# Attention plus channel mixing on eight cores: the last batch's softmax denominators on TensorE, statistics at another place, and a first exponential ahead of each branch

## The edit

The head sums of the last batch are made by TensorE: 32 matmuls with the identity as weights add the eight head blocks of four steps in two PSUM banks, and `log_den` reads PSUM for this batch. VectorE's `sum1` and `sum23` are left out there. The statistics of tiles "H", 0 and 1 stand between `sum1` and the second stage, and their aggregates and biases between the second and the third stage, of batches 66 to 70. The loads of these tiles are issued one step earlier. Some transposes use other banks, the second tile's statistics (`pre_stat(2)`) stand ahead of the last scalings, and the order of contexts and transposes in the drain is changed. One exponential of a 128x1 tile is the first ScalarE instruction of each branch form.

```diff
+    def stats_aggr(slot, tb, prev_use):          # bn_aggr, +eps, pow: split from stats_end
...
     def ahead_dma(n):
-        if n == NIT - 25:
+        if n == NIT - 26:
             for t in ("H", 0, 1):
                 load_tile(t)
...
-    def ahead_stat(n):
-        if n % 4 != 2 or n < NIT - 22:
+    def ahead_stat(b, step):
+        i = b - (NB - 6)
+        if i < 0 or i > 4:
             return
-        i = (n - NIT + 22) // 4
-        t = ("H", 0, 1)[i // 2]
-        if i % 2 == 0:
-            stats_half(x1[xslot[t]], order[t], 0, [xl_tok[t]])
-            if i:
-                nbias_op(("H", 0)[i // 2 - 1])
+        t = ("H", 0, 0, 1, 1)[i]
+        if step == 0:
+            for h in ((0, 1), (0,), (1,), (0,), (1,))[i]:
+                ahead_half[t] = stats_half(x1[xslot[t]], order[t], h, [xl_tok[t]])
+        elif i in (0, 2, 4):
+            aggr2[t], rstd2[t] = stats_aggr(order[t], ahead_half[t], None)
         else:
-            aggr2[t], rstd2[t] = stats_end(x1[xslot[t]], order[t], None)
+            nbias_op({1: "H", 3: 0}[i])
...
         def sum23(b):
             t1 = ("v", P.count["v"])
+            ahead_stat(b, 0)
             t2 = P.op("vector", [t1], ...)
+            ahead_stat(b, 1)
             den_tok[b] = P.op("vector", [t2, r_tok.get(b - 2)], ...)
...
+        def last_sum():
+            def part(n, hf):
+                q, o = n - (NIT - 4), (n - (NIT - 4)) // 2 * 512 + n % 2 * W
+                src = eg[(n // 2) % ring]
+                def pe(e):
+                    r = None
+                    for g in range(hf * 4, hf * 4 + 4):
+                        r = e.matmul(ps[:, o:o + W], ident[:],
+                                     src[:, (n % 2) * GW + g * W:(n % 2) * GW + (g + 1) * W],
+                                     start=(q % 2 == 0 and g == 0), stop=(q % 2 == 1 and g == 7))
+                    return r
+                return P.op("tensor", [e_act[NIT - 1, 0], e_act[n, hf]], pe)
+            for n in range(NIT - 4, NIT):
+                for hf in range(2):
+                    den_tok[NB - 1] = part(n, hf)
+
         def log_den(b):
-            ln_tok[b] = P.op("scalar", [den_tok[b]], lambda e: e.activation(
-                den[b % 2][:], den[b % 2][:], AF.Ln))
+            src = den[b % 2][:] if b < NB - 1 else psap(0, [[512, 2], [1, 2 * W]])
+            ln_tok[b] = P.op("scalar", [den_tok[b], r_tok.get(b - 2)], lambda e: e.activation(
+                den[b % 2][:], src, AF.Ln))
...
+        P.op("scalar", [], lambda e: e.activation(kmx[:, 0:1], mhalf[:, 0:1], AF.Exp))
         load_q(0)
...
-            if j == 1 and n < NIT:
+            if j == 1 and b < NB - 1:
                 sum1(b, 0)
...
-            if n < NIT:
-                ahead_stat(n)
-            if j == 3 and n < NIT:
+            if j == 3 and b < NB - 1:
                 sum1(b, 1)
                 sum23(b)
...
         context(0)
+        last_sum()
         pre_tr("H")
-        context(1)
         pre_tr(0)
-        first_prev()
-        x_part(0)
         log_den(NB - 1)
         recip(NB - 1)
+        pre_stat(2)
         scale(NB - 1, 0)
         scale(NB - 1, 1)
+        first_prev()
         norm_act(1)
+        x_part(0)
         prev_part(0)
-        context(2)
-        context(3)
+        for i in range(1, 5):
+            context(i)
+        tr_free[0] = run["ln"][NB - 1]
         pre_tr(1)
-        context(4)
         x_part(1)
         prev_part(1)
...
         mix(0, 24)
-        pre_stat(2)
```

More of the change, by code:

```diff
@@ L261, in stats_end @@
     def stats_end(src, slot, prev_use):
-        tb = stats_half(src, slot, 1, [])
+        return stats_aggr(slot, stats_half(src, slot, 1, []), prev_use)
+    def stats_aggr(slot, tb, prev_use):
         ta = P.op("vector", [tb, prev_use], lambda e: e.bn_aggr(
@@ L568, in ahead_dma @@
             load_wf(1, wrT, run["c_pe"][8 * 32 + 15, 1])
-    def ahead_stat(n):
-        if n % 4 != 2 or n < NIT - 22:
+    ahead_half = {}
+    def ahead_stat(b, step):
+        i = b - (NB - 6)
+        if i < 0 or i > 4:
             return
-        i = (n - NIT + 22) // 4
-        t = ("H", 0, 1)[i // 2]
-        if i % 2 == 0:
-            stats_half(x1[xslot[t]], order[t], 0, [xl_tok[t]])
-            if i:
-                nbias_op(("H", 0)[i // 2 - 1])
+        t = ("H", 0, 0, 1, 1)[i]
[4 more added lines that the diff above has]
+            aggr2[t], rstd2[t] = stats_aggr(order[t], ahead_half[t], None)
         else:
-            aggr2[t], rstd2[t] = stats_end(x1[xslot[t]], order[t], None)
+            nbias_op({1: "H", 3: 0}[i])
     def attention(safe):
@@ L800, in attention @@
                 norm_act(0)
-                run["end"] = (log_den, recip, scale)
-            if j == 1 and n < NIT:
+                run["end"] = (last_sum, log_den, recip, scale)
+                run["ln"] = ln_tok
+            if j == 1 and b < NB - 1:
                 sum1(b, 0)
@@ L808, in attention @@
                 scale(b - 1, 0)
-            if n < NIT:
-                ahead_stat(n)
-            if j == 3 and n < NIT:
+            if j == 3 and b < NB - 1:
                 sum1(b, 1)
                 sum23(b)
-                if n == NIT - 1:
-                    nbias_op(1)
+            if n == NIT - 1:
+                nbias_op(1)
             if j == 3 and 1 <= b < NB:
@@ L827, in channel_mix, with tr_bank @@
         tr_free = {}
+        def tr_bank(t):
+            return {"H": 3, 0: 2, 1: 0}.get(t, order[t] % 2)
         def pre_tr(t):
             i = order[t]
-            tb = 2 if t == 1 else i % 2
+            tb = tr_bank(t)
             def pe(e):
@@ L848, in first_prev @@
             ev_tok["H"] = P.op("scalar", [tx_tok["H"]], lambda e: e.activation(
-                ap(pT[0], 0, [[256, 8]]), ap_bf16_cols(0, 0), AF.Identity, scale=cvec[:, 32:33]))
+                ap(pT[0], 0, [[256, 8]]), ap_bf16_cols(3, 0), AF.Identity, scale=cvec[:, 32:33]))
         def x_part(t):
-            tb, c, tt = (2 if t == 1 else order[t] % 2), t // 2, t % 2
+            tb, c, tt = tr_bank(t), t // 2, t % 2
             P.op("scalar", [tx_tok[t], mix_tok.get(c - 2)], lambda e: e.activation(
@@ L895, in k_u @@
         def k_u(c, dj):
-            b, cp = (2, 3, 0, 1)[dj % 4] if c == 0 else ffn_bank(), c % 2
+            b, cp = (3, 2, 1, 0)[dj % 4] if c == 0 else ffn_bank(), c % 2
             def pe(e):
@@ L910, in k_u_first @@
         def k_u_first():
-            banks = (2, 3, 0, 1)
+            banks = (3, 2, 1, 0)
             for cj in range(8):
@@ L976, in channel_mix @@
         last = NSL - 1
-        log_den, recip, scale = run["end"]
+        last_sum, log_den, recip, scale = run["end"]
         context(0)
+        last_sum()
         pre_tr("H")
-        context(1)
         pre_tr(0)
-        first_prev()
-        x_part(0)
         log_den(NB - 1)
         recip(NB - 1)
+        pre_stat(2)
         scale(NB - 1, 0)
         scale(NB - 1, 1)
+        first_prev()
         norm_act(1)
+        x_part(0)
         prev_part(0)
-        context(2)
-        context(3)
+        for i in range(1, 5):
+            context(i)
+        tr_free[0] = run["ln"][NB - 1]
         pre_tr(1)
-        context(4)
         x_part(1)
@@ L1002, in channel_mix @@
         mix(0, 24)
-        pre_stat(2)
         load_wf(2, wvT, c_pe[8 * 32 + 23, 1])
-        fbank[0], fbank[1], fbank[2], fbank[3] = ev_tok["H"], ev_tok[0], ev_tok[1], e_last
+        fbank[3], fbank[2], fbank[1], fbank[0] = ev_tok["H"], ev_tok[0], run["ln"][NB - 1], ev_tok[1]
         k_u_first()
```

## What the kernel has to compute

```python
def reference(x, Wq, bq, Wk, bk, Wv, bv, W_r, W_k, W_v, mu_r, mu_k):   # x: 4 x 4096 x 1024 f32
    h = layernorm(x)
    q, k, v = ((h @ W + b).reshape(4, 4096, 8, 128) for W, b in ((Wq, bq), (Wk, bk), (Wv, bv)))
    s = einsum("bngh,bmgh->bnmg", q, k) / 32
    p = softmax(s, axis=-1)              # over the 8 heads g, for each pair (n, m)
    x = x + einsum("bnmg,bmgh->bngh", p, v).reshape(4, 4096, 1024)
    h = layernorm(x)
    prev = h shifted by one row, first row 0
    xr, xk = mu_r * h + (1 - mu_r) * prev, mu_k * h + (1 - mu_k) * prev
    return x + sigmoid(xr @ W_r.T) * (square(relu(xk @ W_k.T)) @ W_v.T)
```

## Where the time went without the edit

| | |
|---|---|
| median of 3 runs | 1135.11 us (1134.56 to 1135.31) |
| profiled execution, its own time | 1136.23 us |
| its span on the slowest core | 1134.7 us (cores: 1128.3 to 1134.7) |
| TensorE matmul busy | 992.2 us, 87% |
| VectorE busy | 906.4 us, 80% |
| ScalarE busy | 841.5 us, 74% |
| granted TensorE clock, mean of a core | 0.990 to 0.997 |
| chain that ended last | PE 63%, ACT 20%, issue 8%, DVE 6% |

### One profiled run, no edit

One profiled execution on the slowest core, in us unless ns is written; L12 is line 12 of the kernel. 1 busy time (PEld: TensorE's weight loads), 2 busy tenths in 40 slices (PEclk: granted clock), 3 DMA queues, 4 the chain that ended last, 5 costly groups with the idle time before them and its releaser, 6 DMA issues.

```text
span 1134.7 us, 20319 instructions; the slowest of 8 cores (1128.3 to 1134.7 us)
## 1 busy us (share of the span) xinstructions
PE 992.2 (87%) x7290; PEld 668.0 (59%) x7290; DVE 906.4 (80%) x936; ACT 841.5 (74%) x1112; POOL 78.8 (7%) x144
## 2 busy tenths in 40 slices
PE   4799999999998888788887888878888887999998
PEld 2444444444466666676666667666676666656654
DVE  5614755456479999999999999999999999768755
ACT  2581132223289999999999999999999998765652
POOL 2200001011000000000000000000000010110000
PEclk9899999989999999999999999999999999999999
DMA  8772324553011222212222122221320454434411
GB/s 255 232 259 66 104 84 101 114 128 72 1 50 20 60 43 51 46 27 69 43 60 36 28 60 44 68 34 21 68 44 2 123 174 161 111 110 118 124 57 76
DMA packets 65364, 94.82 MB, mean 84 GB/s; under 512 B 46172, under 2 KB 46300, under 8 KB 64096
## 3 DMA queue, kind: packets, MB, share of 16 engines
q1 hardware_dynamic: 61904, 78.80, 24.0%
q0 software_dynamic: 3360, 14.70, 8.2%
HBM read 70.40 MB, written 36.73 MB: 94 GB/s over the span
## 4 chain that ended last, share of the span: by engine, by line
PE 63%; ACT 20%; issue 8%; DVE 6%; DMA 1%; SPq 1%; ACTq 0%; POOL 0%; DVEq 0%; POOLq 0%
PE ps L367 22%; PE ps L630 14%; PE ps L695 10%; ACT eg L644 9%; PE ps L936 5%; ACT den L674 5%; ACT rr L678 5%; PE ps L901 5%; PE ps L950 5%; DVE cx L726 2%; DMA xs<-x 1%; DVE d L658 1%; ACT cx L710 1%; PE ps L600 1%; DVE eg L684 1%
## 5 line engine op out<-in xcount | busy, mean ns | idle before, releaser
L644 ACT ACTIVATE eg<-ps 128x912 bf16<-128x912 f32 x576 | 508.7, 933 | 7.1 <-PE ps L630 7.0
L695 PE MATMUL ps<-eg,vN 128*128 128x228 bf16 x2304 | 314.3, 261 | 65.7 <-DVE eg L684 61.4
L630 PE MATMUL ps<-qsl,kT 128*128 128x228 bf16 x2304 | 319.4, 260 | 44.5 <-ACT eg L644 43.7
L684 DVE TENSOR_TENSOR eg<-eg,rr 128x3648 bf16<-128x3648 bf16 x144 | 295.8, 2055 | 3.0 <-ACT rr L678 1.4
L695 PEld LDWEIGHTS ps<-eg,vN 128*128 128x128 bf16 x2304 | 219.1, 97 | 85.7 <-issue 80.5
L630 PEld LDWEIGHTS ps<-qsl,kT 128*128 128x128 bf16 x2304 | 193.4, 96 | 124.6 <-issue 101.5
L658 DVE TENSOR_TENSOR d<-eg 128x1824 bf16<-128x1824 bf16 x144 | 158.6, 1102 | 0.0
L367 PE MATMUL ps<-xnT,wk 128*128 128x512 bf16 x480 | 109.5, 388 | 1.4 <-ACT xnT L310 1.3
L323 ACT ACTIVATE kT<-ps,cvecsb 128x512 bf16<-128x512 f32 x64 | 43.8, 690 | 76.9 <-PE ps L367 68.8
L367 PE MATMUL ps<-wv,xnT 128*128 128x512 bf16 x448 | 98.0, 379 | 1.9 <-ACT wv L232 1.9
L329 ACT ACTIVATE qst<-ps,cvecsb 128x512 bf16<-128x512 f32 (+1 forms) x40 | 24.1, 605 | 97.5 <-PE ps L367 69.2
(11 more groups left out here) (77 smaller groups left out, 800.9 us busy)
## 6 DMA issues: line engine op xcount, KB each, us to landing
xt<-x SPq DMA_DIRECT2D x26, 512.0 KB, 5.2
x<-x1d SPq DMA_DIRECT2D x17, 512.0 KB, 6.3
x1d<-x SPq DMA_DIRECT2D x9, 912.0 KB, 6.9
x1d<-cx POOLq DMA_DIRECT2D x18, 456.0 KB, 7.1
out<-x SPq DMA_DIRECT2D x15, 512.0 KB, 3.1
qd<-qst SPq DMA_DIRECT2D x5, 1024.0 KB, 5.7
kst<-wk SPq DMA_DIRECT2D x16, 256.0 KB, 14.6
kst<-wq SPq DMA_DIRECT2D x8, 512.0 KB, 16.0
```

What stands on the lines that cost most here:

```text
L630: r = e.matmul(ps[:, (g // 2) * 512 + (g % 2) * W:(g // 2) * 512 + (g % 2) * W + W], kT[:, k * D + g * 128:k * D + g * 128 + 128], qsl[sl ...
L644: e_act[n, hf] = P.op("scalar", [tok, free], lambda e: e.activation(dst, src, AF.Exp, scale=1.0 / 32.0))
L684: u_tok[q] = P.op("vector", [r_tok[b]], lambda e: e.tensor_tensor(dst, dst, ap(rr[b % 2], h * 2 * W, [[W, 2], [0, 8], [1, W]]), op=OP.mult))
L695: r = e.matmul(ps[:, o:o + W], vN[:, k * D + g * 128:k * D + g * 128 + 128], src[:, (n % 2) * GW + g * W:(n % 2) * GW + (g + 1) * W], star ...
```

## On the chip

About level: a run takes 0.2% less time than it did.

The changed kernel takes 1133.17 us (lowest 1132.48) against 1135.41 us before (lowest 1134.56): 2.2 us less, a ratio of 0.998 with a 95% interval of 0.9971 to 0.9989. In some executions a few of the cores are granted a lower clock and the time is 1 to 10% longer; without these, as in the ratios and in all times of the experiments, it is 1132.97 us against 1135.35 us, 2.4 us less. The profiled execution took 1133.37 us, its span on the slowest core (core 0) is 1131.8 us.

What follows compares the result with a forecast made beforehand. VectorE was taken to pace the last six score batches, then a relay to the K matmuls, with TensorE nearly gapless behind; 0.5 + 2.1 + 0 = 2.6 us off 1135.1, forecast 1132.6 us, 8 in 10 between 1130.9 and 1134.8.

Steps and rivals of the forecast that it cites:

- the same relay: End of scores to first K matmuls: last head sums on VectorE, logarithm and exponential on ScalarE, scaling, contexts, mixing.
- The total: Whole kernel: 0.5 + 2.1 = 2.6 us off 1135.1, or 1132.5; with hand-over losses 1132.6 us.
- The statistics between head sums: Last score batches, VectorE: about twelve 0.1 us gaps filled, 1.2 us, less about 0.7 us before the last denominators; net 0.5 us.
- The last batch: Head sums as 32 identity products on TensorE, about 3.5 us; last reciprocal starts near 950.5, 2.2 us earlier.
- From the reciprocal to the K matmuls: First K matmuls, at 960.96, wait for ScalarE's copies and mixing and move by nearly as much, 2.1 us.
- The early table load: Start of attention: 1.28 us load moved ahead, but ScalarE waits there for TensorE's V projection until 311.46; counted 0.
- The rival that ends slower: Drain: 32 products and transposes delay contexts and mixing 3.5 us, saving only 1 us: 1137.6; slower by over 0.2%: 0.08.

## Afterwards

### Why the prediction was right in its total and wrong in its terms

**The main cause.** The gain comes from the layer-norm statistics of the first tiles of the second part, which now stand between the dependent head sums of batches 66 to 70 and no longer in the last batch. With this part alone (and the tiles' loads one step earlier) the kernel took 1133.19 us against 1136.17 us (ratio 0.9971, 0.9959 to 0.9983); the whole change gave 0.998. Moving the last head sums to TensorE with the new order of the drain, alone, gave 1134.38 us (0.9985). Statistics and sums together, without the tiny exponential, gave 0.997 (0.996 to 0.998): the sums add little to the statistics, since both shorten the same relay. In stages, first scores to end in the mean of the cores: 826.4 us before, 823.9 with the statistics alone, 824.7 with the sums alone, 823.2 and 823.7 in two profiles with both, 825.0 with the tiny exponential on top. The tiny exponential alone cost 1.1 us by this measure; an estimate from these numbers is that the statistics with it would gain 2.5 - 1.1 = 1.4 us, which is all that the whole change gained.

**The total, forecast at 1132.6 us with 2.6 us gained.** Measured were 1133.17 us and 2.2 us. It came out near because one term was too small, one too large, and one had the wrong sign: that these errors cancel is luck.

**The statistics between head sums, forecast at 0.5 us.** The reciprocal of a batch is ScalarE's exp(-log) of its denominators, counted from 0 to 71; from reciprocal 65 to 70 it got 1.45 us shorter. The forecast took 0.1 us for each of twelve filled gaps, less 0.7 us for one half-tile statistic with its aggregate, which were said to come before the last denominators now instead of behind them. The order of the kernel before says otherwise: they stood before the last head sums there too, on VectorE of core 0

```profile
941.54 0.69 DVE L255 BATCH_NORM_STATS2 bn<-x 128x6 f32<-128x512 f32 x1
942.33 0.21 DVE L263 BATCH_NORM_AGGREGATE mv<-bn 128x2 f32<-128x12 f32 x1
942.46 1.08 DVE L658 TENSOR_TENSOR d<-eg 128x1824 bf16<-128x1824 bf16 x1
943.64 1.11 DVE L664 TENSOR_TENSOR d<-d 128x1824 bf16<-128x1824 bf16 x1
944.86 1.11 DVE L667 TENSOR_TENSOR den<-d 128x912 f32<-128x912 bf16 x1
```

so that this work was moved and not added: it cost in batch 66 and came off the last batch. The filled gaps came out about as forecast: batch 68 went from 9.06 us to 8.80 us (start of the denominators of one batch to the start of the next), 0.26 us for two gaps, and batches 67 and 69, which had a half statistic and an aggregate in front of the first head sum, from 9.30 us to 8.80 us. In batch 70 the last head sum waits 0.34 us behind the aggregate, and nothing is gained (9.06 us before, 9.15 us after). Of the gain of two gaps, most is in the first: an independent step starts 0.08 us before the end of the step in front of it, a dependent one 0.10 us after. The extra work of batch 66 cost 0.40 us in place of 0.7. Where the clock of TensorE did not fall in this stretch, with the statistics at their old place (one core of a kernel with a tiny copy added), it took 46.11 us, and 45.33 us with them moved: 0.78 us are the order of the steps.

What the forecast left out is the clock, the other 0.67 us. In the kernel before, seven cores had it halved between 912 and 921 us or near 930 us and again near 950 us, core 6 once. On its core 7 (windows view, the busy time of PE, PEld, DVE, ACT and POOL, then the granted clock, the DMA share and GB/s):

```profile
913.20:917.20 4.00, 2.01 (x21) 1.57 (x19) 4.00 (x4) 3.34 (x5) 0.31 (x1) 1.00 0.89 257
917.20:920.90 3.70, 3.69 (x23) 2.68 (x21) 3.70 (x5) 2.77 (x4) 0.00 (x0) 0.54 1.05 409
```

and in its timeline ScalarE then waits for scores and, one batch later, VectorE for the reciprocal:

```profile
920.52 3.69 ACT L644 ACTIVATE eg<-ps 128x912 bf16<-128x912 f32 x4 [0.59 <-PE ps L630]
...
926.83 2.06 DVE L684 TENSOR_TENSOR eg<-eg,rr 128x3648 bf16<-128x3648 bf16 x1 [0.49 <-ACT rr L678]
```

The batch with a half statistic and an aggregate took 9.30 us where the clock stayed full and 9.88 us here, with the same work. TensorE had been busy for 2.01 of 4.00 us before the clock fell; it had waited 1.99 us for a scaling on VectorE, which comes 0.5 us sooner with the statistics moved. The kernel before, then the changed kernel, core 7 of each:

```profile
916.40 0.55 PE L695 MATMUL ps<-eg,vN 128*128 128x228 bf16 x4 [1.99 <-DVE eg L684]
```

```profile
915.77 0.55 PE L721 MATMUL ps<-eg,vN 128*128 128x228 bf16 x4 [1.49 <-DVE eg L710]
```

With the statistics moved, 1.49 us is TensorE's longest wait between reciprocals 65 and 70, and no core had its clock halved there in any of four profiles, 32 cores. With the statistics at their old place, four profiles too, every core waited 1.99 us and 31 of 32 had it halved. That the shorter wait is what keeps the clock up is not shown by a run of its own.

A VectorE step that waits for the step before it costs time here, 0.10 + 0.08 us more than one that doesn't wait. The Trainium skill, page "VectorE: DVE Perf Modes", section "The DRAIN you can't avoid", has it that a semaphore after each of eight copies cost nothing extra; this trace differs from that by the 0.18 us for each such pair.

**The last batch, forecast at 2.2 us to the reciprocal.** The products themselves were sized right: 32 in 3.31 us, forecast 3.5. The gap from last exponential to last reciprocal fell from 6.06 us to 4.20 us where TensorE had its full clock, 1.9 us. The missing 0.3 us: the products started 0.3 us before the end of the last exponential and not 0.8 us, since 12 context matmuls stand ahead of them. But in the changed kernel five of eight cores had the clock halved just ahead of the products, the contexts in front of them took 2.44 us in place of 1.34, the products started late, and the gap was 5.5 to 5.8 us: 0.3 to 0.5 us gained. The slowest core was one of these. The two parts of the change overlap here: with the statistics moved alone and the sums still on VectorE the gap was 5.18 us, with the sums moved alone 4.20 us, with both and a full clock 4.20 us too. So beside the moved statistics TensorE's sums gain 1.0 us at full clock and lose 0.3 to 0.7 us at half. The step that failed is pricing the products and what stands ahead of them at full clock in a stretch where TensorE has just idled for 1.8 us.

The Trainium skill, page "TensorE: Matmul & The Clock Gate", Part 1, has two levels of the clock, 1.2 and 2.4 GHz, set by how busy the engine has been. The traces agree in the two levels; but the same instructions after the same 1.8 us of idling ran at 1.2 GHz on five cores and at 2.4 GHz on three, and what picks the cores no run here shows.

**From the reciprocal to the K matmuls, forecast to move along.** It did: 8.07 us before, 8.14 after. Under this equality two things changed. Before, TensorE's 40 contexts at a half clock set it on seven cores (7.9 to 8.3 us; on core 6, at full clock there, 7.23 us). After, it is 8.14 us on every core whatever the clock, because ScalarE now has one more full copy (1.0 us) and a small one (0.28 us) behind the reciprocal, and TensorE waits 1.17 us for the mixing.

**The early table load, forecast at 0.** This is the term with the wrong sign. The load does come off the way, 0.2 us by the first reciprocal. But with this one instruction four pauses of 0.25 us come up on ScalarE, and the last exponential is 1.0 us later: 639.49 us after the first scores against 638.46 with the instruction added to the kernel before, 636.92 and 636.98 against 638.00 with it taken out of the changed kernel. The pauses stand at the same four exponentials on all eight cores, 53.3 us apart. A tiny copy in its place brings the same four. Whether the shift of ScalarE's instruction stream or the earlier table load makes them stays open, since copy and load moved together.

The load itself took 1.28 us and the next activation started 1.30 us after the load had started. The Trainium skill, page "ScalarE: Activation LUTs", section "What ACT_TABLE_LOAD costs", has about 1283 ns for it, which agrees, and a drain of about 1380 ns behind it, which the trace doesn't have: the next activation started 0.02 us after the load's end.

**The rival that ends slower,** 32 products queued ahead of four contexts that push everything back by 3.5 us, did not come about: on core 0 and on core 7 the K matmuls still waited 1.17 us for the mixing, so the contexts had room.

**What the profiles don't settle.** From first scores to end the changed kernel gains 1.4 us in the mean of the cores, the median time 2.2 us. The earlier loads, the new order of the drain and the other banks were not measured apart. The slowest core also depends on when its attention part starts (308.07 us for the slowest core before, 306.00 us after), which the change does not touch; one profile each can't divide the rest.

### What to carry to other kernels

Where an engine is at its limit, put independent small work between its dependent steps: a dependent pair cost 0.18 us more than an independent one here, and moving such work out of the last batch gave 0.9 us more. Read TensorE's granted clock in the stretch that a change touches: 0.67 of the 1.45 us gained in batches 66 to 70 were clock. Work moved to TensorE behind an idle stretch should be priced at both clocks; the way from the last exponential to the last reciprocal got 1.9 us shorter at one and 0.3 to 0.5 us at the other. And measure a one-instruction addition by itself, over the whole stretch that it shifts: here it gained 0.2 us where it stands and lost 1.2 us far behind it.

### What the runs showed of the hardware that had not been expected

- One more instruction at the head of a ScalarE stream brought four pauses of 0.25 us, 53.3 us apart, on all eight cores of the three kernels that had it, and none on any core in the five profiles of kernels without it.
- The clock fell to 1.2 GHz in some cores and not in others of the same execution: five of eight, three of eight and one of eight ahead of the sums in three profiles with the statistics moved and the sums on TensorE, none of eight with the statistics at their old place, where it had fallen some 27 us earlier.
- A tiny copy pulled the exponential's table load ahead of itself (1.28 us at 305.30), though the copy came first.
